# Two shared tiles ahead of the routed loop, and the weight splits moved off the seams between stages

### What does this kernel compute?

```
x   = x + attention(layernorm(x), ctx, mask)
xf  = layernorm(x)                                  # 2048 x 512
top, idx = top_k(xf @ router_w + router_b, 2)
gates    = softmax over the two
expert(x, w1, w3, w2) = (silu(x @ w1) * (x @ w3)) @ w2      # 512 -> 256 -> 512
out = x + sum_k gates_k * routed[idx_k](xf) + shared[0](xf) + shared[1](xf)
```

### Which lines change?

The first two shared tiles are both done whole (unsplit) ahead of the routed loop: the row tile for tile 0 is made within the last attention tile (step "again"), 14 clock-keeping matmuls there are dropped and 3 put behind the first turn, and part of the second tile (its down product) stands between the first rows' turns and the loop. The turned and split rows of shared tile 2 are made before the loop too. Expert 0 is split within attention, at the entry of the second batch, by ACT and POOL. POOL splits the shared weights into the ring slots of experts 4 and 5 once those have been used, during the routed loop. The slots of the rows (needed by the gathers) are computed after the plan instead of in it.

```diff
-PROBS_AT = RING * WEXP
+PROBS_AT = EARLY * WEXP
-           after q_cast 0, after q_cast 1, after mask, after kv 0, old router, after kv 1, old rank, after clock 6"""
-OLD_ALONE = "old h_turn, old clock 3, old router, old clock 5, old rank, old clock 14, old rows_end"
+           after q_cast 0, after q_cast 1, after mask, early e_split, after kv 0, old router, after kv 1, old rank, after clock 6"""
+OLD_ALONE = "old h_turn, old clock 3, old again, old router, old clock 5, old rank, old rows_end"
...
-        part_w = [big_r[:, i * SHARED * WEXP:(i + 1) * SHARED * WEXP] for i in range(2)]
+        part_w = [big_r[:, at:at + SHARED * WEXP] for at in (0, RING * WEXP)]
+        h_first = [probs_r[:, 3 * D:4 * D], p_sb_r[:]]
+        g_second = p_sb[0]
...
 # GpSimd, in attention
+                    if step == "e_split":
+                        whole, of_part, pieces = expert_parts(0)
+                        pool.wait_ge(e0_big, 1)
+                        for w in pieces:
+                            ins = nc.gpsimd.tensor_tensor(of_part[SMALL][:, w], whole[:, w], of_part[BIG][:, w].bitcast(F32), ALU.subtract)
+                        ins.then_inc(e0_parts, 1)
...
 # GpSimd, after attention
-            pool.wait_ge(e0_parts, 1)
             for e in range(1, E):
...
+            for n in range(SHARED):
+                at = PAIRS_AT + 1 + RING + n
+                units = pool.value_load(unit_tab[0:1, at:at + 1], min_val=1, max_val=UNITS_MAX)
+                wait_apart(pool, r_down, BASE + units, pool_waited)
+                pieces = [slice(o, o + PIECE) for o in range(n * WEXP, (n + 1) * WEXP, PIECE)]
+                for w in pieces:
+                    ins = nc.gpsimd.tensor_copy(part_w[BIG][:, w], shared_w[:, w])
+                ins.then_inc(w_big, 1)
+                pool.wait_ge(w_big, n + 1)
+                for w in pieces:
+                    ins = nc.gpsimd.tensor_tensor(part_w[SMALL][:, w], shared_w[:, w], part_w[BIG][:, w].bitcast(F32), ALU.subtract)
+                ins.then_inc(w_parts, 1)
...
 # TensorE
             h_turn(0)
-            shared(0)
-            keep_clock(12)
-
-
-            pe.wait_ge(hs_t_ok, 2)
-            pe.wait_ge(down_ok, BASE + 1)
+            keep_clock(3)
+            up_whole(0)
+            h_turn(1)
+            up_whole(1)
+            down_whole(0)
             pe.wait_ge(plan_ok, 1)
...
             for k in range(2):
                 rows_turn(0, k)
+            down_whole(1)
+            h_turn(2)
+            pe.wait_ge(down_ok, BASE + 2)
             pe.wait_ge(e0_parts, 1)
...
-            wait_apart(pe, r_y, BASE + 2 * pairs, pe_waited)
-            shared(1)
...
             pe.wait_ge(w_parts, SHARED)
-            up_parts(2)
+            up_parts(2, h_first)
+            wait_apart(pe, r_y, BASE + 2 * pairs, pe_waited)
             h_turn(3)
...
 # ScalarE
+                    if step == "e_split":
+                        act.wait_ge(early_in[0], 16 * 3)
+                        for w in pieces:
+                            ins = nc.scalar.copy(of_part[BIG][:, w], whole[:, w])
+                        ins.then_inc(e0_big, 1)
...
-            for e in range(SHARED):
-                w = slice(e * WEXP, (e + 1) * WEXP)
-                nc.scalar.copy(part_w[BIG][:, w], shared_w[:, w]).then_inc(w_big, 1)
...
 # VectorE: the four pick/slots steps move behind plan_ok and gate(0)
+            h_again(1)
...
+            gate(0)
...
+            gate(1, g_second, p_ps)
+            add_down(0, o_ps)
...
-            h_again(1)
-            gate(0)
-            dve.wait_ge(early_in, 16 * 3 * EARLY)
-            expert_split(nc.vector, 0, e0_big, 1).then_inc(e0_parts, 1)
-            add_down(0)
...
+            h_again(2)
+            add_down(1, m_ps)
+            h_split(2, h_first, p_ps[1])
             with dve.Fori(0, pairs) as p:
...
-            h_again(2)
-            weights_small(0)
-            gate(1)
-            h_split(2)
-            weights_small(1)
-            add_down(1)
-            mix(0, 0)
             h_again(3)
             gate(2)
             h_split(3)
             gated_split(2)
+            mix(0, 0)
             mix(0, 1)
```

More of the change, by code:

```diff
@@ L202, in build @@
         shared_w = sb("shared_w", [P, SHARED * WEXP])
+        probs_at = next_at()
         probs = sb("probs", [P, 4 * D])
@@ L208, in build @@
         mask8 = sb("mask8", [P, WIDE.keys], U8)
-        p_sb = [sb(f"p_sb{i}", [P, D]) for i in range(2)]
+        p_sb0 = sb("p_sb0", [P, D])
+        p_sb1_at = next_at()
+        p_sb = [p_sb0, sb("p_sb1", [P, D])]
         x_sb = sb("x_sb", [P, D])
@@ L311, in build @@
         k_part = [big_r[:, KEYS_AT + i * KEYS:KEYS_AT + (i + 1) * KEYS].rearrange("p (c k) -> p c k", c=DC) for i in range(2)]
-        part_w = [big_r[:, i * SHARED * WEXP:(i + 1) * SHARED * WEXP] for i in range(2)]
+        part_w = [big_r[:, at:at + SHARED * WEXP] for at in (0, RING * WEXP)]
+        probs_r = nc.alloc_sbuf_tensor_at("probs_r", [P, 4 * D], F32R, offset=probs_at)
+        p_sb_r = nc.alloc_sbuf_tensor_at("p_sb_r", [P, D], F32R, offset=p_sb1_at)
+        h_first = [probs_r[:, 3 * D:4 * D], p_sb_r[:]]
+        g_second = p_sb[0]
         h_part, g_part = ([q_r[:, (i + k) * D:(i + k + 1) * D] for k in range(2)] for i in (0, 2))
@@ L325, in prob, with expert_parts @@
             return home[:, width.at(h) + first:width.at(h) + first + n]
+        def expert_parts(e):
+            at = e % RING * WEXP
+            return (big[:, ring_at[SMALL] + at:ring_at[SMALL] + at + WEXP],
+                    [big_r[:, ring_at[i] + at:ring_at[i] + at + WEXP] for i in range(2)],
+                    [slice(o, o + PIECE) for o in range(0, WEXP, PIECE)])
         def expert_split(engine, e, big_done, n):
[L329 to L332, removed]
+            whole, of_part, pieces = expert_parts(e)
             for w in pieces:
@@ L360, in build @@
         mask_in, weights_in, small_in, shared_in = [sem(f"mask_in{i}") for i in range(2 * B)], [sem(f"weights_in{i}") for i in range(4)], sem("small_in"), sem("shared_in")
-        early_in, late_in, x_in, mask8_in, ctx_in = sem("early_in"), [sem("late_in0"), sem("late_in1")], sem("x_in"), sem("mask8_in"), sem("ctx_in")
+        early_in, late_in, x_in, mask8_in, ctx_in = [sem("early_in0"), sem("early_in1")], [sem("late_in0"), sem("late_in1")], sem("x_in"), sem("mask8_in"), sem("ctx_in")
         g_zero, k_step, k_big, q_step, mid_in = (sem(n) for n in ("g_zero", "k_step", "k_big", "q_step", "mid_in"))
@@ L403, in batch @@
                         order = STEPS[width]
-                        tile(width, entry_order(width), {"old": f - 1, "after": f} if b else {"after": f}, first=True, b=b)
+                        tile(width, entry_order(width), {"old": f - 1, "after": f, "early": f} if b else {"after": f}, first=True, b=b)
                         tile(width, order, {"next": f, "after": f + 1, "start": f}, first=True, b=b)
@@ L421, in attend @@
                         tile(WIDE, STEPS[WIDE], {"new": b * TB + i})
-                tile(WIDE, "new rows_end", {"new": NT - 1})
+                tile(WIDE, "new e_split, new again, new rows_end", {"new": NT - 1})
         @block.sync
@@ L511, in batch @@
                         load_experts(*shared, b * (SHARED // B), SHARED // B, shared_in)
-                        load_experts(*routed, b * (EARLY // B), EARLY // B, early_in)
+                        load_experts(*routed, b * (EARLY // B), EARLY // B, early_in[b])
                         tiles(width, b, first, begun=1)
@@ L534, in _ @@
                 load_experts(*shared, 0, SHARED, shared_in)
-                load_experts(*routed, 0, EARLY, early_in)
+                for b in range(B):
+                    load_experts(*routed, b * (EARLY // B), EARLY // B, early_in[b])
             load_experts(*routed, EARLY, RING - EARLY, mid_in)
@@ L671, in _ @@
             pool.wait_ge(o_proj_ps, NT)
-            pool.wait_ge(early_in, 16 * 3 * EARLY)
+            pool.wait_ge(early_in[1], 16 * 3)
             pool.wait_ge(mid_in, 16 * 3 * (RING - EARLY))
-            pool.wait_ge(e0_parts, 1)
             for e in range(1, E):
@@ L850, in h_turn, with up_whole @@
                 pe.wait_ge(hs_ok, t + 1)
-                turn(m_ps, h_f).then_inc(hs_turned, 1)
-            def shared(t):
+                turn(p_ps[1] if isinstance(t, int) and t == SHARED else m_ps, h_f).then_inc(hs_turned, 1)
+            up_bank = [bank[0:2], [p_ps[0][:], p_ps[1][:]]]
+            gated_whole = [g_t, g_second]
+            down_bank = [m_ps, o_ps]
+            def up_whole(t):
                 pe.wait_ge(hs_t_ok, t + 1)
@@ L859, in shared, with down_whole @@
                         for c in range(DC):
-                            ins = nc.tensor.matmul(bank[n][:, f * P:(f + 1) * P], up[:, c, f * P:(f + 1) * P],
+                            ins = nc.tensor.matmul(up_bank[t][n][:, f * P:(f + 1) * P], up[:, c, f * P:(f + 1) * P],
```

(63 more changed lines are left out.)

### Where does the old version spend its time?

One profiled execution on the slowest core, in us unless ns is written; L12 is line 12 of the kernel. 1 busy time (PEld: TensorE's weight loads), 2 busy tenths in 40 slices (PEclk: granted clock), 3 DMA queues, 4 the chain that ended last, 5 costly groups with the idle time before them and its releaser, 6 DMA issues.

```text
span 789.3 us, 16047 instructions
## 1 busy us (share of the span) xinstructions
PE 718.3 (91%) x4790; PEld 576.0 (73%) x4791; DVE 465.5 (59%) x1490; ACT 255.9 (32%) x804; POOL 273.2 (35%) x329
## 2 busy tenths in 40 slices
PE   0889999988799999999987899999999989999996
PEld 0558888755668888888865577777777767888884
DVE  6455776753355566666635644445444475777775
ACT  0035566541036555666610212222222230000000
POOL 5132334421212244433215689619000052222221
PEclk9989999988989999999999999999999999999998
DMA  9550111210051011104017256535323313222332
GB/s 342 166 189 16 42 41 41 74 64 31 18 172 32 16 43 42 40 28 148 28 35 263 81 168 205 186 107 172 93 93 94 105 58 104 80 80 92 93 94 66
DMA packets 39494, 75.77 MB, mean 96 GB/s; under 512 B 7633, under 2 KB 13777, under 8 KB 38929
## 3 DMA queue, kind: packets, MB, share of 16 engines
q1 hardware_dynamic: 26688, 40.27, 15.9%
q0 software_dynamic: 7568, 25.43, 9.8%
q10 hardware_dynamic: 5184, 9.44, 3.2%
HBM read 48.65 MB, written 26.48 MB: 95 GB/s over the span
## 4 chain that ended last, share of the span: by engine, by line
PE 79%; DVE 10%; issue 4%; ACT 4%; DMA 2%; SPq 1%; POOL 0%; DVEq 0%; POOLq 0%; ACTq 0%
PE s_ps L907 13%; PE s_ps L943 10%; PE o_ps L839 10%; PE m_ps L777 8%; PE s_ps L770 7%; PE o_ps L960 5%; PE p_ps L829 5%; PE m_ps L927 4%; PE s_ps L801 3%; PE o_ps L927 3%; PE m_ps L705 3%; PE s_ps L860 2%; PE m_ps L813 2%; PE p_ps L705 2%; ACT probs L1005 1%
## 5 line engine op out<-in xcount | busy, mean ns | idle before, releaser
L907 PE MATMUL s_ps<-big_r,q_r 128*128 x432 | 103.5, 395 | 1.1 <-DVE q_r L1378 1.1
L839 PE MATMUL o_ps<-bias_v,p_sb 128*128 128x96 f32 (+2 forms) x768 | 102.5, 278 | 1.8 <-ACT p_sb L1009 1.8
L839 PEld LDWEIGHTS o_ps<-bias_v,p_sb 128*128 128x128 f32 x768 | 95.8, 195 | 8.8 <-issue 3.8
L907 PEld LDWEIGHTS s_ps<-big_r,q_r 128*128 128x128 f32 x432 | 79.8, 188 | 23.1 <-issue 7.0
L1005 ACT ACTIVATE probs<-probs,neg_max 128x128 f32<-128x128 f32 (+1 forms) x192 | 81.4, 429 | 44.5 <-DVE neg_max L1211 44.5
L1009 ACT COPY p_sb<-p_ps 128x512 f32<-128x512 f32 x96 | 54.5, 583 | 113.6 <-PE p_ps L829 113.4
L943 PE MATMUL s_ps<-big_r,q_r 128*128 128x512 f32 x336 | 81.8, 400 | 2.6 <-DVE big_r L1307 1.9
L943 PEld LDWEIGHTS s_ps<-big_r,q_r 128*128 128x128 f32 x336 | 63.2, 191 | 16.6 <-DVE big_r L1307 2.7
L636 POOL DMA_INDIRECT expert_in<-h_sb,slot_u x32 | 33.9, 1061 | 114.0 <-DVE slot_u L1263 108.3
L777 PE MATMUL m_ps<-big,o_t 128*128 128x512 f32 x128 | 64.5, 642 | 2.8 <-ACT o_t L996 2.8
L770 PE MATMUL s_ps<-x_t,big 128*128 128x128 f32 x512 | 62.4, 278 | 2.0 <-ACT x_t L993 2.0
(11 more groups left out here) (214 smaller groups left out, 1328.9 us busy)
## 6 DMA issues: line engine op xcount, KB each, us to landing
expert_out<-probs ACTq DMA_DIRECT2D x36, 256.0 KB, 2.0
big<-in_L_ffn_routed_w_dram SPq DMA_DIRECT2D x12, 512.0 KB, 7.7
big<-in_L_ffn_routed_w_dram POOLq DMA_DIRECT2D x12, 512.0 KB, 5.6
x_sb<-expert_in SPq DMA_DIRECT2D x19, 256.0 KB, 2.6
xn<-expert_in SPq DMA_DIRECT2D x19, 256.0 KB, 2.8
x_sb<-in_x_dram SPq DMA_DIRECT2D x17, 256.0 KB, 2.6
big<-in_mask_BxSxS_bk_dram SPq DMA_DIRECT2D x4, 1024.0 KB, 9.4
out_dram<-acc SPq DMA_DIRECT2D x16, 256.0 KB, 2.0
```

Of the source, the lines that this page charges most:

```text
L839: ins = nc.tensor.matmul(o_ps[:, h * DH:h * DH + cols], p_sb[n % 2][:, k * P:(k + 1) * P], vals[width][:, tile_k * D + h * DH:tile_k * D + ...
L907: ins = nc.tensor.matmul(bank[k], row_part[k][i][:, c * P:(c + 1) * P], big_r[:, ds(at[k] + (ring_at[j] + c * 2 * F), 2 * F)], start=c == ...
```

### How fast was the old version?

| what | value |
|---|---|
| time, median of 3 | 788.32 us (787.72 to 788.91) |
| the profiled execution's own time | 791.05 us |
| its span | 789.3 us |
| busy PE, DVE, ACT, POOL | 718.3, 465.5, 255.9, 273.2 us |
| POOL by slice of 19.7 us, from slice 21 (414 us) on | 5 6 8 9 6 1 9 0 0 0 0 0 5 2 2 2 2 2 2 1 |
| routed loop, PE | 446.2 to 635.0 us |
| granted clock, 426.7 to 435.6 us | 0.82 |
| granted clock, 657.7 to 665.1 us | 0.77 |
| a scatter or fill issued by POOL | about 1.0 us and 0.3 us between two |

### Did it help?

Run time went down by 0.77%.

The changed kernel took 783.22 us (median of 20 runs, 778.85 to 789.94) against 790.08 us for the kernel before (20 runs, 786.31 to 797.5). The ratio is 0.9923, 95% interval 0.9903 to 0.9943: about 6.1 us faster, with 1.6 us to either side; the two medians differ by 6.9 us. Ratios compare executions in which the chip ran undisturbed, medians are over all. The profiled execution, at 780.92 us with a span of 779.2 us, lies near the fast end of its runs.

The account below looks back on a forecast made before the run. TensorE was taken to bound the kernel through the routed loop and most of the shared one. Sum: 788.3 - 14.2 + 4.9 = 779.0, a little more for a partly low clock: 779.3 us, between 775.8 and 783.5.

Parts of the forecast that it names:

- about 14 us go from the back: Seam behind the routed loop: tile 2's first split product starts as the loop ends, saving about 14 us (14.2 in the sum).
- the loop starts 4.9 us later: Seam before the routed loop: shared tile 1's products come on top there, so the loop starts 4.9 us later.
- half of the added tile hides in the old wait: Before the routed loop: about half of added shared tile 1 hides in TensorE's old wait, until about 444.
- expert 0's split in attention: nothing: Batch entry in attention: expert 0's split falls where GpSimd and ScalarE idle, so it changes the time by nothing.
- the clock partly low in the first up product: First up product, before the routed loop: a partly low clock adds a little, raising 779.0 to 779.3 us.
- The strongest way to slower, weights split too late (790.2 us): Experts 4 and 5 end late in the loop; TensorE waits 10.9 us for the shared weights' split; slower overall: 0.06.

### Why was the prediction right or wrong?

The forecast was 779.3 us, in a range of 775.8 to 783.5, for a kernel at 788.3: a gain of 9.0. Measured were 783.2 for a kernel at 790.1, and a gain of 6.1 by the ratio of the two sets of runs (0.9923; 6.9 by the medians). The direction was right and the time is just inside the range, but about a third of the gain is missing.

**The main cause of the outcome.** The change takes 14.9 us from the stretch behind the routed loop and puts 10.0 us into the stretch in front of it. What it takes is mainly TensorE's wait for the split shared weights and the unsplit tile 1 that filled part of that wait: with the weights split behind the loop again and all else as changed, TensorE waited 11.05 us and the kernel took 798.9 us, slower than the 790.9 us of the kernel before in the same comparison. Neither move gives this alone: the stretch behind the loop is 1.2 us shorter than before with tile 1 moved and the weights late, 6.5 with the weights early and tile 1 behind the loop, and 14.9 with both.

**Step "about 14 us go from the back": right.** The first split product starts as the loop ends, 14.2 us earlier against the loop's end than before. A further gain of 1.6 from a product that no longer runs at the low clock (5.78 against 7.37) was partly given back in a wait for a gathered row tile; the stretch is 14.9 shorter.

**Step "the loop starts 4.9 us later": this is the term that failed; it measured 10.0.** Against the last rank matmul, the end of attention on TensorE, I had the first routed product at 31.4 us; it came at 36.6. By parts:

- The start. I let the first up product begin 4.55 us after that matmul, since its row tile is ready early. It began at 7.97: 3.4 too late. TensorE's first instruction after the conditional block comes 5.5 to 5.8 us after the rank matmul whatever stands between: 5.78 before, 5.60 after, 5.83 with the 14 matmuls put back, and 5.47 for a matmul that needs no data. Before, the waiting was covered by those matmuls and could be read as their cost. The turn and three clock matmuls behind it then ran at a granted clock of 0.50, the lower of its two levels, after 5.4 us without work, and took another 1.1 us more than I had; with the 14 matmuls put back the product began at 7.13. The Trainium skill, "Runtime: NRT & Kernel Launch", section "Instruction fetch mechanics", says that a taken branch to a target outside the pages held forces a fetch before execution goes on. The 5.5 to 5.8 us fit that; the runs here show that it is no wait for data, not that it is the fetch.
- The two tiles' products: 25.2 us, where I had 26.0. Right.
- The end. From the second down product to the loop I had 0.9; it was 3.4. VectorE, whose order was gates, rows' small parts, row tile, addition, ended the addition of tile 1 1.5 us after the down product, where I had 0.8, and 1.9 us pass from there to the first routed product. I had taken the loop to start right behind the addition. The 1.9 us are the same in six kernels (1.90 to 1.94), among them the one with the gates moved away.

These are +3.4, -0.8 and +2.5, together the missing 5.1. They are read from one trace; in the further kernels with both tiles in front and expert 0's split in attention this stretch, 36.6 here, was 34.2 to 36.4.

**Step "half of the added tile hides in the old wait": right in size, wrong in reason.** With tile 1 put back behind the loop and all else as changed, the kernel took 787.7 us, 4.5 more by the medians and 2.8 by the ratios to before, whose intervals overlap. In its trace the front was 6.5 shorter, of which 2.4 went to a first routed product at the low clock (8.17 against 5.75), and the back 8.4 longer. So by the traces the tile costs 4.1 in front and saves 8.4 behind. But the front is long without it too: 30.0, against 26.5 before. There TensorE waits 4.61 for VectorE, whose four steps for the rows' slots, moved behind the first gate, take 4.0 us in place of 1.6 beside GpSimd's split of expert 1, which the change starts sooner. And the wait of the kernel before, until 444, was not for the rows' loads as I wrote: the turn came 0.76 after VectorE's addition, which stood behind its split of expert 0. With that split moved into attention and tile 1 behind the loop, the loads were issued as late (18.8 us after the last rank matmul, 19.0 before), but the first row tile was turned at 21.2 instead of 24.4.

**Step "expert 0's split in attention: nothing": missed as a gain; as a cost neither shown nor refuted.** With it back on VectorE behind the plan, the front grew by 9.3 us and the kernel took 795.3 us beside 785.2 for the kernel before (one run each). VectorE's split took 14.2 us there, against 5.8 before, beside GpSimd's. In attention the entry of the second batch took 48.5 us in the changed kernel, 50.8 before and 46.8 with the early split taken out, but it varied from 47.5 to 51.2 among kernels that have it.

**Step "the clock partly low in the first up product": right for that product, but it added nothing there.** It took 8.89 at a granted clock of 0.80, as it had taken 8.87 before at 0.82, and 8.87 was in the forecast already; the 0.3 us added for it were not needed. What the low clock cost anew were the turn and the clock matmuls ahead of it.

```profile
414.30:422.20 7.90, 2.50 (x10) 1.71 (x11) 3.92 (x21) 0.59 (x1) 4.69 (x7) 0.79 0.68 235
419.85:422.24 2.39, 2.37 (x8) 1.66 (x9) 2.04 (x8) 0.59 (x1) 1.78 (x3) 0.50 0.34 118
422.20:431.10 8.90, 8.90 (x67) 8.90 (x66) 4.93 (x18) 0.38 (x1) 7.36 (x9) 0.80 0.54 208
431.10:450.80 19.70, 16.28 (x97) 11.58 (x95) 12.65 (x20) 2.82 (x7) 19.53 (x22) 1.00 0.20 54
```

These are stretches of the changed kernel (the second, part of the first, holds the turn and the clock matmuls): bounds, length, busy time of PE, weight loads, DVE, ACT and POOL, then the granted clock, DMA share and GB/s.

**The strongest way to slower, weights split too late (790.2 us), did not come.** GpSimd ended the split of the shared weights at 580.2, 59.6 us before the loop's end, and then stood idle for 62.95 us until the gathers.

```profile
572.67 7.53 POOL L710 TENSOR_TENSOR big_r<-shared_w,big_r 128x512 fp32r<-128x512 f32 x6
643.15 0.18 POOL L719 COPY slot_g<-slots 128x2 uint32 x1 [62.95 <-DMA expert_out<-probs]
```

**What stays open.** From the end of attention on, the two traces differ by 4.7 of the measured 6.1 us. The rest lies within the interval and within the spread of attention, whose length differed by 3.5 us among six kernels that hardly differ there. Whether the early split changes anything in attention, what TensorE does in the 5.5 us behind the block and in the 1.9 us ahead of the loop, and why the end of the front took 3.4 us in the changed kernel and 2.7 to 2.9 in four others was not settled.

### What carries over to other kernels?

Work moved from behind a seam to in front of it is worth the difference of the two idle times, so read both seams to their last wait: here 14.9 us gone behind and 10.0 us new in front. Where idle time is filled with clock-keeping matmuls, look at what would come next without them; the filler may cover a fixed cost (5.6 us behind a conditional block), and its removal then wins nothing: with it put back the next product even started 0.8 us sooner, in one run. When a long GpSimd pass starts earlier, price VectorE's work on tiles in SBUF beside it higher: here casts took 3.6 times, comparisons of two tensors 3.1 times and subtractions 1.8 times as long.

### What did the runs show of the hardware?

- VectorE beside GpSimd: a comparison of two tensors in SBUF took 0.43 us alone and 1.35 beside GpSimd's subtractions; six casts took 2.10 alone and 7.46; the gate operations that read PSUM kept their 0.42, and so did a reduction of one SBUF tensor. GpSimd slowed as well: its casts of one expert took 6.14 in place of 3.40 beside VectorE's subtractions. The Trainium skill, "SBUF — State Buffer", section "SBUF: two separate sides", describes one pair of ports shared by the two engines and held by one of them for a whole instruction; the traces agree, since one of GpSimd's subtractions takes 1.3 us and VectorE's comparison (1.35) and casts (1.24 each) beside them last about as long.
- From the last rank matmul inside the conditional block to TensorE's first instruction behind it took 5.5 to 5.8 us in eight kernels, clock matmuls queued inside the block not counted; VectorE's idle time there was 3.0 to 3.5 us.
- After 5.4 us without work TensorE's turn ran at a granted clock of 0.50 and took 1.09 us.
- With 14 matmuls queued ahead of the block's end the first turn behind it ran at full speed (0.63 us), yet the up product that followed took 8.95 us at a granted clock of 0.82, where the second one took 7.41; and the first routed product after a wait of 4.61 us took 8.17 in place of 5.75, at a granted clock of 0.65.
